# A residual x added by an accumulating transfer instead of from a kept copy

### Which function is being tuned?

```python
def _layernorm(x, axis=-1, eps=1e-05):
    m = jnp.mean(x, axis=axis, keepdims=True)
    v = jnp.var(x, axis=axis, keepdims=True)
    return (x - m) / jnp.sqrt(v + eps)
...
def layer(x, src, dst, edge_attr, W1, b1, W2, b2, W3, b3, ln_gamma, ln_beta):
    h = jnp.maximum(_layernorm(x), 0.0)
    agg = jax.ops.segment_sum(edge_attr, dst, num_segments=50000)
    h = jnp.concatenate([h, agg], axis=-1)
    h = jax.nn.relu(h @ W1 + b1)
    h = jax.nn.relu(h @ W2 + b2)
    h = h @ W3 + b3
    h = _layernorm(h) * ln_gamma + ln_beta
    return x + h
```

### Which lines change?

`x_keep` and its semaphore are gone. In each turn GpSimd adds beta to `result`, waits for that sum, and issues a transfer that reads the group of x from HBM again and adds it to `result` in SBUF. In the next turn, after the load of x and before the next group's sum, it waits until this transfer has landed and issues the store. For the last group VectorE adds beta and then x from `x_in`. The load of x no longer waits for `x_keep`.

```diff
@@ -37,7 +37,6 @@
 EDGE_BUFS = 4
 OUT_BUFS = 4
 PAIR = 2
-KEEP = 8
 LOOP_FROM = 6
 LOAD_X_AHEAD = 5
 LOAD_E_AHEAD = 4
@@ -170,7 +169,6 @@
 
 
         x_in = sb("x_in", [P, X_BUFS, GROUP])
-        x_keep = sb("x_keep", [P, KEEP, GROUP])
         edges = sb("edges", [P, EDGE_BUFS, WINS, P])
         stats = sb("stats", [P, PAIR, ROWS, 6])
         mean_var = sb("mean_var", [P, PAIR, ROWS, 2])
@@ -232,7 +230,8 @@
         s_std1 = sem("std1_ready")
         s_rstd1 = sem("rstd1_ready")
         s_hat = sem("x_hat_ready")
-        s_keep = sem("x_keep_ready")
+        s_beta = sem("beta_added")
+        s_xadd = [sem(f"x_added{i}") for i in range(OUT_BUFS)]
         s_hot = sem("one_hot_ready")
         s_xps = sem("x_ps_ready")
         s_aggps = sem("agg_ps_ready")
@@ -287,17 +286,10 @@
         def is_last(t):
             return isinstance(t.g, int) and t.g == LAST
 
-        def kept(t):
-            slot = t.g % KEEP if isinstance(t.g, int) else t.g & (KEEP - 1)
-            if t.general:
-                slot = 0
-            return x_keep[:, bass.ds(slot, 1), :].rearrange("p o (r f) -> p (o r) f", r=ROWS)
-
-        def add_kept(eng, t):
+        def add_beta(eng, t):
             eng.wait_ge(s_scaled, t.g + 1)
-            eng.wait_ge(s_keep, t.g + 1)
             r = result[:, t.ring(OUT_BUFS), :, :]
-            eng.tensor_tensor(r, r, kept(t), ALU.add).then_inc(s_out, 1)
+            eng.tensor_tensor(r, r, beta_all[:, :].unsqueeze(1).to_broadcast([P, ROWS, P]), ALU.add).then_inc(s_beta, 1)
 
         def store_result(eng, t, signal):
             skip = LAST_SKIP if is_last(t) else 0
@@ -376,7 +368,7 @@
                 def turn(at):
                     load_edges(at(LOAD_E_AHEAD))
                     if is_last(at(-2)):
-                        sp.wait_ge(s_out, LAST + 1)
+                        sp.wait_ge(s_out, 1)
                         store_result(sp, at(-2), s_last_stored)
                         sp.wait_ge(s_last_stored, 16)
                 sp.wait_ge(s_ix, IX_STARTS[1])
@@ -445,7 +437,6 @@
                     return
                 wait_count(pool, s_hat, t.g - t.depth(X_BUFS) + 1)
                 wait_count(pool, s_hat_act, t.g - t.depth(X_BUFS) + 1)
-                wait_count(pool, s_keep, t.g - t.depth(X_BUFS) + 1)
 
             def load_x(t):
 
@@ -455,33 +446,28 @@
                 pool.dma_start(x_in[:, t.ring(X_BUFS), :], x_rows[bass.ds(row, P), :]) \
                     .then_inc(s_x[t.ring(X_BUFS)], 16)
 
-            def keep_x(t):
-                if not there(t):
-                    return
-                pool.wait_ge(s_x[t.ring(X_BUFS)], (t.round(X_BUFS) + 1) * 16)
-
-                wait_count(pool, s_out, t.g - t.depth(KEEP) + 1)
-                pool.tensor_tensor(kept(t), x_in[:, t.ring(X_BUFS), :].rearrange("p (r f) -> p r f", r=ROWS),
-                                   beta_all[:, :].unsqueeze(1).to_broadcast([P, ROWS, P]), ALU.add) \
-                    .then_inc(s_keep, 1)
+            def add_x(t):
+                if not there(t):
+                    return
+                add_beta(pool, t)
+                pool.wait_ge(s_beta, t.g + 1)
+                pool.dma_start(result[:, t.ring(OUT_BUFS), :, :].rearrange("p r f -> p (r f)"),
+                               x_rows[bass.ds(t.g * P, P), :], accum_op=ALU.add).then_inc(s_xadd[t.ring(OUT_BUFS)], 16)
 
             def store(t):
-                pool.wait_ge(s_out, t.g + 1)
+                if not there(t):
+                    return
+                pool.wait_ge(s_xadd[t.ring(OUT_BUFS)], (t.round(OUT_BUFS) + 1) * 16)
                 store_result(pool, t, s_stored[t.ring(OUT_BUFS)])
-
-            def add_and_store(t):
-                if not there(t):
-                    return
-                add_kept(pool, t)
-                store(t)
 
             def fast():
                 def turn(at):
                     wait_for_slot(at(LOAD_X_AHEAD))
-                    keep_x(at(3))
                     load_x(at(LOAD_X_AHEAD))
+                    if not is_last(at(-3)):
+                        store(at(-3))
                     if not is_last(at(-2)):
-                        add_and_store(at(-2))
+                        add_x(at(-2))
                 all_turns(pool, turn)
                 for i in range(OUT_BUFS):
                     pool.wait_ge(s_stored[i], 16 * len(range(i, LAST, OUT_BUFS)))
@@ -489,8 +475,13 @@
             def general():
                 def turn(t):
                     load_x(t)
-                    keep_x(t)
-                    add_and_store(t)
+                    add_beta(pool, t)
+                    pool.wait_ge(s_beta, t.g + 1)
+                    r = result[:, t.ring(OUT_BUFS), :, :]
+                    pool.tensor_tensor(r, r, x_in[:, t.ring(X_BUFS), :].rearrange("p (r f) -> p r f", r=ROWS), ALU.add) \
+                        .then_inc(s_out, 1)
+                    pool.wait_ge(s_out, t.g + 1)
+                    store_result(pool, t, s_stored[t.ring(OUT_BUFS)])
                 general_turns(pool, turn)
                 pool.wait_ge(s_stored[0], 16 * GROUPS)
 
@@ -859,8 +850,12 @@
                     if is_first(at(1)):
                         copy_located()
                     if is_last(at(-2)):
-                        dve.wait_ge(s_out, LAST)
-                        add_kept(dve, at(-2))
+                        last = at(-2)
+                        dve.wait_ge(s_beta, LAST)
+                        add_beta(dve, last)
+                        dve.wait_ge(s_beta, LAST + 1)
+                        r = result[:, last.ring(OUT_BUFS), :, :]
+                        dve.tensor_tensor(r, r, x_rows_of(last), ALU.add).then_inc(s_out, 1)
                 all_turns(dve, turn)
 
             def general():
```

### What did one profiled run look like?

The page is one execution under the profiler, slowest core; times in us unless marked ns, Lnnn a source line. Parts: engine busy times, 40 slices in busy tenths (PEclk is TensorE's granted clock), DMA queues, the critical chain, the costliest instruction groups (busy, mean ns, idle before and its releaser), DMA issues.

```text
span 548.7 us, 16029 instructions
## 1 busy us (share of the span) xinstructions
PE 515.1 (94%) x3184; PEld 419.0 (76%) x3185; DVE 515.3 (94%) x2013; ACT 500.5 (91%) x1675; POOL 361.7 (66%) x408
## 2 busy tenths in 40 slices
PE   3699999999999999999999999999999999999980
PEld 2578878788788788788887777878888788788870
DVE  6889999999999999999999999999999999999952
ACT  2289999999999999999999999999999999999981
POOL 5657666667667667666676666766676677677631
PEclk9999999999999999999999999999999999999995
DMA  4356566565565555555655555555565565565311
GB/s 125 109 164 198 181 189 184 169 184 178 170 178 178 174 177 173 181 179 163 191 181 160 181 163 176 171 178 178 165 188 180 161 190 178 163 185 182 118 41 54
DMA packets 102105, 91.07 MB, mean 166 GB/s; under 512 B 13160, under 2 KB 89445, under 8 KB 102084
## 3 DMA queue, kind: packets, MB, share of 16 engines
q0 software_dynamic: 15760, 51.43, 28.5%
q1 hardware_dynamic: 86324, 39.41, 25.4%
HBM read 65.19 MB, written 25.60 MB: 165 GB/s over the span
## 4 chain that ended last, share of the span: by engine, by line
PE 87%; DVE 7%; issue 2%; ACT 1%; POOL 1%; DVEq 0%; ACTq 0%; POOLq 0%
PE agg_ps L998 22%; PE h_ps L1021 15%; PE y_ps L1031 14%; PE h_ps L1011 11%; PE h_ps L1012 8%; PE h_ps L1013 8%; PE x_ps L984 8%; DVE result L835 1%; DVE stats L758 1%; DVE x_hat L791 1%; DVE one_hot L816 1%; ACT squares L581 0%; DVE agg_lo L809 0%; PE agg_ps L911 0%; DVE mean_var L767 0%
## 5 line engine op out<-in xcount | busy, mean ns | idle before, releaser
L300 POOL TENSOR_TENSOR result<-result,x_keep 128x512 f32<-128x512 f32 x97 | 122.7, 1265 | 90.3 <-DVE result L835 90.3
L998 PE MATMUL agg_ps<-one_hot,edges 128*128 128x88 f32 (+1 forms) x1176 | 144.7, 273 | 0.1
L998 PEld LDWEIGHTS agg_ps<-one_hot,edges 128*128 128x128 f32 x1176 | 140.3, 193 | 0.4 <-issue 0.4
L1031 PEld LDWEIGHTS y_ps<-w3c,h 128*128 128x128 f32 x784 | 102.8, 191 | 48.2 <-issue 45.9
L464 POOL TENSOR_TENSOR x_keep<-x_in,beta_all 128x512 f32 (+1 forms) x98 | 127.0, 1297 | 15.4 <-issue 8.6
L835 DVE SCALAR_TENSOR_TENSOR result<-y_ps,rstd,gamma_all 128x128 f32<-128x128 f32 x392 | 109.3, 338 | 0.2
L1031 PE MATMUL y_ps<-w3c,h 128*128 128x128 f32 x784 | 103.4, 275 | 1.4 <-ACT y_ps L573 1.4
L1021 PE MATMUL h_ps<-h,w2s 128*128 128x512 f32 x196 | 104.2, 613 | 0.1
L581 ACT ACTIVATE squares<-y_ps 128x128 f32<-128x128 f32 x392 | 102.3, 280 | 0.0
L305 POOL DMA_DIRECT2D out_dram<-result x97 | 54.6, 563 | 61.3 <-POOL result L300 61.3
L530 ACT ACTIVATE x_hat<-x_in,neg_mean,rstd 128x128 f32<-128x128 f32 x196 | 85.2, 484 | 0.0
(11 more groups left out here) (108 smaller groups left out, 757.1 us busy)
## 6 DMA issues: line engine op xcount, KB each, us to landing
edges<-in_edge_attr_dram SPq DMA_DIRECT2D x588, 64.0 KB, 1.9
x_in<-in_x_dram POOLq DMA_DIRECT2D x98, 256.0 KB, 2.9
out_dram<-result POOLq DMA_DIRECT2D x97, 256.0 KB, 2.5
dst_i<-in_dst_dram SPq DMA_DIRECT2D x1, 195.3 KB
out_dram<-result SPq DMA_DIRECT2D x1, 168.0 KB
w<-in_L_gnn_W_dram SPq DMA_DIRECT2D x2, 64.0 KB, 2.4
dst_win<-in_dst_dram,row_i POOLq DMA_INDIRECT x5, 2.6
w2s<-in_L_gnn_W_dram SPq DMA_DIRECT2D x1, 64.0 KB, 2.6
```

Of the source, the lines that this page charges most:

```text
L300: eng.tensor_tensor(r, r, kept(t), ALU.add).then_inc(s_out, 1)
L998: last = pe.matmul(sums[:, :, q:q + n], edges[:, t.ring(EDGE_BUFS), w, :], hots[:, w, :, 0:n], start=True, stop=True)
L1031: last = pe.matmul(y[:, r * P:(r + 1) * P], h2[:, t.ring(PAIR), r * P:(r + 1) * P], w3c[:, :], start=False, stop=(r == ROWS - 1), skip_gro ...
```

### What were the times without the change?

| what | before |
|---|---|
| time, median of 3 runs (lowest to highest) | 551.32 us (551.03 to 552.17) |
| the profiled execution: its time, its span | 550.34 us, 548.7 us |
| busy share of the span: TensorE, VectorE, ScalarE, GpSimd | 94%, 94%, 91%, 66% |
| GpSimd: sum of result and x_keep (L300) | 122.7 us, 97 instructions |
| GpSimd: x + beta into x_keep (L464) | 127.0 us, 98 instructions |
| bytes moved, mean rate | 91.07 MB, 166 GB/s |
| chain of work that ended last: TensorE, VectorE | 87%, 7% of the span |

### What was predicted before the run?

Before, TensorE, VectorE and ScalarE together bound the kernel; after, a 6.0 us GpSimd cycle, 0.86 us over the turn. Over some 90 turns that is 77 us: 551 + 77 + 3, about 631 us, range 562 to 715 us.

### What happened to the run time?

The kernel now needs 38.4% more time.

The kernel after the change takes 763.6 us (median of 4 runs, 761.86 to 766.04) against 551.45 us before (now 4 runs, 551.03 to 552.17). The ratio is 1.384, with a 95% interval of 1.382 to 1.387: 212 us slower, above the forecast range.

What follows compares the result with a forecast made beforehand.

Steps and rivals of the forecast that it cites:

- the sum of the cycle: On GpSimd within one turn: add 1.26, to issue 0.68, landing 3.4, semaphore 0.1, store issue 0.56; 6.0 us against 5.14.
- The landing, estimated at 3.4 us: The accumulating transfer on GpSimd's queue: a load of x lands in 2.9 us; reading result as well makes 3.4 us.
- The way from the landing to the store's issue: On GpSimd, between landing and store: about 0.1 us for the semaphore, besides 0.56 us to issue the store.
- The term for the last stores: At the kernel's end: the last stores come about 3 us later, as a landing now stands before them.
- The branch for a slow accumulation: GpSimd's cycle, if accumulation is twice as slow as a load: near 7 us, and the time above 700 us.
- The delay was to reach VectorE through the stored semaphores: From GpSimd to VectorE: as result has four buffers, the delay arrives through these semaphores after a few turns.
- The strongest way to the other side: Landing within 2.5 us, cycle fits the turn, VectorE freer beside GpSimd: about 546 us; chance of faster 0.07.
- The rival that the extra bytes are the cost: Posed with the experiments: the third 256 KB transfer itself costs, by its load on the 16 DMA engines; no chance given.

### Why was the prediction wrong?

The main cause of the measured slowdown is the one forecast: GpSimd adds beta, issues the accumulating transfer, and must see that transfer landed before it issues the store and may go on to the next group. This cycle takes 7.33 us in the mean (96 cycles, from 40.7 to 744.5 us of the trace), longer than the turn of the kernel before, 5.18 us in the mean. With the same transfers and the store one turn later still, so that the wait is over before it begins, the kernel took 533.4 us instead of 763.6. The wait thus costs 230 us; 212 us are measured against the kernel before, as the engines without the wait are some 18 us faster than in that kernel. The direction was right; the size was wrong by a factor of about 2.65 (631 - 551 = 80 us forecast, 212 measured), and the time lay above the range's upper end of 715 us. The step that failed is the sum of the cycle: two of its terms were put too small, and as only the excess over the turn counts, that more than doubled the slowdown.

- **The landing, estimated at 3.4 us, measured 4.1 us in the median (4.2 in the mean).** The estimate took the plain load's 2.9 us and added half a microsecond for reading the destination. With the accumulation replaced by a plain load to a spare tile, the landing was 3.0 us and the kernel 643.8 us, so the accumulation costs about 1.1 us of landing, not 0.5. The landing is counted from the start of the issuing instruction, and that instruction alone took 0.90 us instead of 0.55. The load of x issued behind it is not the reason: with that load moved behind the store the landing stayed at 4.1 us. The Trainium skill, DMA: Bandwidth & Descriptors, Rules for kernel authors, says that an accumulating DMA reads its destination and writes it later; the longer landing agrees with an added read, but no run here separates its parts.
- **The way from the landing to the store's issue, taken as 0.1 us, measured 0.68 us in the median (0.68 to 0.77 us in four cycles of the chain).** This is the other half of the error, and no row had shown the 0.1 us. The trace of the kernel before had shown the like: 0.68 us passed between GpSimd's sum and the issue of the transfer that waited for it. The prediction counted that term once in the cycle, but the cycle has two such places.
- **The sum.** Forecast: 1.26 + 0.68 + 3.4 + 0.1 + 0.56 = 6.0 us; measured in one cycle of the chain: 1.29 + 0.72 + 4.19 + 0.77 + 0.53, with the gaps between pieces 7.52 us, and over the run 7.33 us in the mean. The two terms above, with their means of 4.2 and 0.65 us, make the whole of the difference of 1.3 us. A cycle 22% longer than forecast gave an excess of about 2.15 us instead of 0.86. Over 96 cycles that is 206 us of the 212. The term for the last stores, 3 us, was about right: after the last sum the kernel after needs 15.4 us, the kernel before 11.7.
- **The branch for a slow accumulation was added up wrongly.** For a landing twice as long as a load's, the prediction put the cycle near 7 us and the time above 700 us. By its own terms, 2.6 + 2 x 2.9 us, that cycle is 8.4 us, and its own sum then gives about 847 us. A cycle near 7 us belongs to a landing of 4.4 us, about 1.5 times a load's; the measured landing was 1.4 times. So the upper end of the range, 715 us, stood near the price of a landing that was wrongly called twice as slow.
- **The delay was to reach VectorE through the stored semaphores; it came through the loads of x.** VectorE waited 205.6 us for x and 5.7 us for stores. The code says why: when VectorE works on turn i, it wants the x that GpSimd loads in its turn i - 2, and the result buffer whose store GpSimd issues already in its turn i - 3. Running behind, GpSimd is late with x first. That this leaves the time the same, as both follow GpSimd's one order of work, is argued and not shown by a run.
- **The strongest way to the other side, a landing inside the turn, with VectorE freer and about 546 us, did not happen here, but its second half was worth more than put.** With the transfer left out (so without x in most of the output) the kernel took 531.6 us, 20 us under the kernel before. VectorE's neg_mean, an instruction on two elements per partition, fell from 396 to 130 ns in the mean and x_hat from 426 to 346 ns, and TensorE became the limit with 100 us busy in 100. The forecast and what was expected of that run had put at most 5 us on this, though the trace of the kernel before held these waits: 85 of 98 neg_mean ended with GpSimd's sum x + beta, 84 of 196 x_hat with its sum into result. It is not the sum x + beta as such: put back, at another moment of the turn, it left the kernel at 533.8 us. A run that moves only GpSimd's sums within the kernel before was not made, so that their moment is the whole of the 20 us is argued from the two traces, not shown by a run.
- **The rival that the extra bytes are the cost** is excluded: with the store one turn later the DMA engines were 96% busy in a middle stretch, against 58% before, loads and stores landed in 4.3 to 5.5 us, and the kernel was the faster one.

### What carries over to other kernels?

When an engine's program issues a transfer and later waits for its landing, add up the loop that this wait closes on that engine: work, each wait-to-issue gap, landing, next issue. If it is longer than the turn, only the excess counts, and small errors in the terms grow in it; here one more turn between issue and wait turned 763.6 us into 533.4 us with no other edit. For a kind of transfer that no trace has shown yet, do not take the landing of its plain cousin for an estimate: here it was 3.0 us against 4.1.

### What did the runs show of the hardware that was not expected?

The accumulating transfer is dearer in each respect that the traces show. With 97 of them, GpSimd's queue moved 29728 packets, with 97 plain loads of the same bytes 23520, and without either 15760: 144 packets a transfer against 80. One issue kept GpSimd busy 0.90 us against 0.55. The packets of GpSimd's queue took 62.4% of 16 engines over a span of 531.5 us with the accumulation and the store one turn later, 31.6% of 530.1 us without the transfer, so about 1.7 us of all 16 engines for each (331.7 - 167.5 us, over 97). The plain load came to about 0.7 us by the same difference (37.1% of 641.9 us is 238.1 us). Both figures hold what the other transfers of the queue took longer beside these.

Instructions of VectorE and GpSimd held each other up while the other ran: in the kernel before, a neg_mean of 130 ns took 380 ns in the median as it ended with GpSimd's sum x + beta, and with that sum put back at another moment, where VectorE's one_hot began first, the sum took 1.68 us in the median instead of 1.29. The Trainium skill, SBUF — State Buffer, section Who interferes with whom, says that a VectorE instruction with two SBUF inputs contends with a GpSimd instruction that reads SBUF, and that the order of issue decides which of them blocks; both traces agree, with these numbers. The x_hat, which reads one tile and two columns, was held up as well, and most of all with the plain load in place of the accumulation: 83 of 196 ended within 0.1 us of the end of GpSimd's sum with beta, and the mean rose to 873 ns, where the median of all was 338 ns.
